# Maxima of chunk 0 a group further ahead, v and turned tiles copied first, chunk 1's split among first-pass units

## The edit

`MAX_DONE` of chunk 0 goes from 1 to 0 and `MAX_TURN` from 2 to 1; `split_max` stands ahead of `causal` on GpSimd. `EARLY` goes from 28 units to 36, `EARLIEST` from 4 to 8. ScalarE copies v tiles 0 to 3 and the turned tiles 4 and 5 ahead of `middle` of pair 0, and v tiles 4 to 7 ahead of `high` of pair 3. TensorE makes v tiles 4 to 7 ahead of the first unit instead of one after every fourth. VectorE does `rest` of pair 0 ahead of two normalizations, and spreads `rest` and `low` of pairs 2 and 3 over the first 16 units.

```diff
-MAX_DONE = [1, 5]
-MAX_TURN = [2, 6]
+MAX_DONE = [0, 5]
+MAX_TURN = [1, 6]
-EARLY = UNITS + 12
-EARLIEST = 4
+EARLY = 2 * UNITS + 4
+EARLIEST = 8
 def units_until(n):
-    knots = [(0, EARLY)] + [(WORK[STEPS.index((a, MAX_DONE[a // NG]))], (a + 2) * UNITS) for a in range(NA - 1)]
+    knots = [(0, EARLY)] + [(WORK[STEPS.index((a, MAX_DONE[a // NG]))], (a + 2) * UNITS) for a in range(1, NA - 1)]
...
 # GpSimd
                 for a, s in STEPS:
-                    causal(l, a, s)
                     if s == MAX_DONE[a // NG] and a + 1 < NA:
                         split_max(l, a + 1)
+                    causal(l, a, s)
                     if s == MAX_TURN[a // NG] and a + 1 < NA:
                         store_max(l, a + 1)
...
 # ScalarE
                 high(l, 0)
-                copy_v(l, 0)
-                copy_v(l, 1)
-                middle(l, 0)
-                copy_v(l, 2)
-                copy_v(l, 3)
-                high(l, 1)
+                for t in range(CT):
+                    copy_v(l, t)
                 copy_side_xT(l, 4)
                 copy_side_xT(l, 5)
-                middle(l, 1)
+                middle(l, 0)
                 copy_side_xT(l, 6)
                 copy_side_xT(l, 7)
+                high(l, 1)
+                middle(l, 1)
                 high(l, 2)
+                for t in range(CT, NT):
+                    copy_v(l, t)
+                high(l, 3)
                 middle(l, 2)
-                high(l, 3)
-                copy_v(l, 4)
                 middle(l, 3)
-                for t in range(5, NT):
-                    copy_v(l, t)
...
 # VectorE
                 rope_products(l, 1)
+                rest(l, 0)
                 normalize(2 * l, 6)
                 normalize(2 * l, 7)
-                rest(l, 0)
                 low(l, 0)
                 rest(l, 1)
                 low(l, 1)
                 rope_products(l, 2)
                 rope_products(l, 3)
-                rest(l, 2)
-                low(l, 2)
-                rest(l, 3)
...
-                for w in range(4):
+                for w in range(0, 4):
+                    pass1_unit(l, w)
+                rest(l, 2)
+                for w in range(4, 8):
+                    pass1_unit(l, w)
+                low(l, 2)
+                for w in range(8, 12):
+                    pass1_unit(l, w)
+                rest(l, 3)
+                for w in range(12, UNITS):
                     pass1_unit(l, w)
                 low(l, 3)
-                for w in range(4, EARLY):
+                for w in range(UNITS, EARLY):
                     pass1_unit(l, w)
...
 # TensorE
+                for t in range(CT, NT):
+                    side_v(l, t)
                 for w in range(UNITS):
                     pass1_unit(l, w)
-                    if w % CT == CT - 1:
-                        side_v(l, CT + w // CT)
```

## What the kernel has to compute

```python
x = x + attn_a(layernorm(x)); x = x + ffn(layernorm(x))   # layer 0
x = x + attn_b(layernorm(x)); x = x + ffn(layernorm(x))   # layer 1
# attention
q, k, v = proj(Wq), proj(Wk), proj(Wv)         # 16 heads of 16
q, k = rope(q), rope(k)
scores = where(causal, -inf, q @ k.T / 4)      # 1024 x 1024 for each head
out = softmax(scores) @ v
y = out @ Wo.T        # attn_a; attn_b has its own orientation
# ffn: 16 experts, the top 2 of each token, plus a shared expert
```

## Baseline

| what | value |
|---|---|
| median of 3 runs | 656.6 us (655.86 to 657.95) |
| the profiled execution | 657.42 us, its span 655.7 us |
| mean granted TensorE clock | 0.884 of full speed |
| TensorE busy | 531.2 us, 81% |
| VectorE busy | 349.0 us, 53% |
| ScalarE busy | 285.1 us, 43% |
| GpSimd busy | 203.0 us, 31% |

### Profiler output for the unedited kernel

How to read it: one execution, slowest core, us unless ns; L and a number is a source line. 1 busy time by engine, 2 the same in 40 slices (tenths; PEclk the granted TensorE clock), 3 DMA queues, 4 the chain that set the end, 5 groups by cost and what they waited for, 6 DMA issues and landing times. The chain is left out here.

```text
span 655.7 us, 8716 instructions
## 1 busy us (share of the span) xinstructions
PE 531.2 (81%) x2717; PEld 254.6 (39%) x2717; DVE 349.0 (53%) x909; ACT 285.1 (43%) x626; POOL 203.0 (31%) x403
## 2 busy tenths in 40 slices
PE   7657778788998988899884567777899989779993
PEld 4323222233332244477642232222333422536773
DVE  3767456576781047222486863565786700672226
ACT  3322453456767643253012234534667676323320
POOL 5331332222312113575331212322213211236740
PEclk7787676799999998899975876877999999989998
DMA  7267230000321463222503760000003413702325
GB/s 265 72 214 222 74 129 2 0 2 10 109 86 31 133 180 116 64 87 73 162 17 108 228 201 29 1 2 2 1 21 97 116 43 91 223 8 80 104 70 192
DMA packets 44838, 60.06 MB, mean 92 GB/s; under 512 B 6718, under 2 KB 38302, under 8 KB 44793
## 3 DMA queue, kind: packets, MB, share of 16 engines
q1 hardware_dynamic: 40936, 50.63, 24.9%
q0 software_dynamic: 3584, 8.36, 4.0%
q10 hardware_dynamic: 272, 0.52, 0.2%
HBM read 43.57 MB, written 15.73 MB: 90 GB/s over the span
## 5 line engine op out<-in xcount | busy, mean ns | idle before, releaser
L914 DVE CUSTOM_DVE_ANT_0 dump<-banks,mask 128x256 bf16<-128x256 f32 (+7 forms) x256 | 181.2, 755 | 100.8 <-PE banks L1186 93.5
L698 ACT ACTIVATE probs<-banks 128x512 f32<-128x512 f32 (+3 forms) x384 | 177.3, 489 | 121.1 <-PE banks L1208 117.1
L1208 PE MATMUL banks<-arena 99*128 99x512 bf16 (+3 forms) x384 | 124.8, 356 | 20.6 <-DMA arena<-shift_T 6.7
L1186 PE MATMUL banks<-arena 96*128 96x512 bf16 (+3 forms) x384 | 107.4, 373 | 31.1 <-DVE rowmax L914 27.6
L555 POOL TENSOR_SCALAR_AFFINE_SELECT probs<-probs 128x256 f32<-128x256 f32 x128 | 52.1, 407 | 190.8 <-ACT probs L698 190.7
L1208 PEld LDWEIGHTS banks<-arena 99*128 99x128 bf16 x384 | 37.6, 103 | 137.3 <-ACT probs L698 84.2
L1221 PE MATMUL banks<-probs,arena 128*17 128x512 f32 (+3 forms) x768 | 90.5, 546 | 0.3
L1186 PEld LDWEIGHTS banks<-arena 96*128 96x128 bf16 x384 | 36.7, 106 | 71.8 <-DVE rowmax L914 46.8
L1494 PE MATMUL banks<-arena,work_all 128*128 128x352 f32 x128 | 43.3, 461 | 0.5 <-ACT work_all L807 0.5
L923 DVE RECIPROCAL recip<-banks 128x16 f32<-128x16 f32 x16 | 4.1, 255 | 72.9 <-PE banks L1228 72.9
L1110 DVE TENSOR_TENSOR probs<-work_all,banks 128x176 f32<-128x176 f32 x32 | 10.8, 338 | 58.7 <-ACT work_all L814 58.7
(11 more groups left out here) (132 smaller groups left out, 646.6 us busy)
## 6 DMA issues: line engine op xcount, KB each, us to landing
arena<-wgu_dram SPq DMA_DIRECT2D x32, 352.0 KB
part_dram<-parts_all SPq DMA_DIRECT2D x24, 256.0 KB, 2.7
arena<-part_dram SPq DMA_DIRECT2D x32, 192.0 KB, 3.0
arena<-wdown_dram SPq DMA_DIRECT2D x32, 176.0 KB
arena<-part_dram SPq DMA_DIRECT2D x32, 128.0 KB, 2.8
probs<-y_dram SPq DMA_DIRECT2D x16, 256.0 KB, 5.0
arena<-part_dram SPq DMA_DIRECT2D x32, 64.0 KB, 2.6
y_dram<-work_all SPq DMA_DIRECT2D x8, 256.0 KB, 3.1
```

The costliest lines, as they stand in the source:

```text
L698: nc.scalar.activation(probs(n, j)[:, 0, 0:width], bank(step_bank(u))[:, 0:width], ACT.Exp, scale=HD ** -0.5).then_inc(s2_read, 1)
L914: nc.vector.tensor_tensor_reduce(out=dump[:, n % 2, 0:keys], in0=span(l, w), in1=mask[:, S - keys:S], scale=1.0, scalar=NEG, op0=ALU.add, ...
L1186: last = nc.tensor.matmul(span(l, w)[:, first:first + width], qk_st[0:SR, g, 0, c, j, t % CT * P:(t % CT + 1) * P], qk_st[0:SR, g, 1, firs ...
L1208: nc.tensor.matmul(bank(step_bank(u))[:, 0:width], qk_st[0:SA, g, 1, kt // CT, j, kt % CT * P:(kt % CT + 1) * P], qk_st[0:SA, g, 0, c, j, ...
```

## Expected

The prediction took the kernel to be bound by hand-overs between engines, not by one busy engine. From 656.6 us it subtracted 10 (turns' waits), 2 (stored maxima) and 1 (starts), giving 643.6 us, range 634 to 653.

## Measured

The kernel now needs 6.1% less time.

The changed kernel takes 617.17 us (median of 4 runs, 614.4 to 619.49) against 657.28 us for the kernel before beside it (median of 4, 655.86 to 658.15): a ratio of 0.939, with a 95% interval of 0.9347 to 0.9433. That is 40 us less. The prediction was 643.6 us with a range of 634 to 653; the direction was right, the size was a third of what came.

The account below looks back on a forecast made before the run.

Parts of the forecast that it names:

- The split's order on GpSimd: Chunk 0's second pass: GpSimd splits maxima after unfinished masking, so TensorE idles; 16.5 us in nine waits over the kernel.
- Two thirds of the turns' waits removed, 10 us: Eight chunk-0 turns carry about 15 us of waits on the split; two thirds counted as removed, 10 us.
- 2 us for the stored maxima: TensorE's short waits for the stored maxima, like the 0.88 us at 79.72, go too: 2 us.
- 1 us for the starts: Layer starts: pair 2 multiplied up to 4 us earlier, against 3.7 us of split pieces and v products; 0.5 us per layer.
- The eight early units only move work: Eight further units before step 0 fill part of the 2.16 us wait at 63.84 and otherwise only move work.
- The way to slower: VectorE, loaded with extra pieces and units, starts second passes about 5 us later; chunk 1 waits anew; 661 us, chance 0.07.

## Looking back

### Why the forecast found the waits and had a third of the size

**Main cause.** Of the 40 us, 35 us come from chunk 0's second pass. There TensorE waited in every group on GpSimd's split of the next group's row maxima, 7.5 us a layer, and for the turned maxima's DMA, 3.2 us in layer 0 and 3.5 us in layer 1; and TensorE's clock ran at its lower level for about half of the time. The change took the waits away, and more than half of that slow time went with them: TensorE's time outside its busy spans fell by 18.9 us and its busy time by 16.0 us. With only the maxima part of the change (split and turn one step earlier, split ahead of the masking, more early units) the kernel took 622.97 us instead of 656.72, 33.8 us less; with only the start's new order it took 647.51 us, 9.2 us less.

**The split's order on GpSimd: right.** The forecast said that the split stands behind a masking that ScalarE has yet to release, and that TensorE idles at the turn meanwhile. Moving the split ahead of that masking, and nothing else, took 18.6 us off (638.15 us) and brought the waits at chunk 0's turns from 15.0 to 2.3 us.

**Two thirds of the turns' waits removed, 10 us: too small.** The forecast counted 10 of 15 us at chunk 0's turns; all 15.0 us went, and over the whole kernel the waits on the split fell from 16.5 us to 0.2 us. The margin that the forecast doubted, a step of about 3 us against 1.6 us of split, was enough, as no turn inside chunk 0 of the changed kernel has an idle gap on the split.

**2 us for the stored maxima: too small.** The 6.7 us of these waits are all gone. 3.5 us of them (2.16 and 1.31) stood ahead of each layer's first step, where eight more early units now fill the time; with 28 early units 2.3 and 1.7 us remained. The others, 3.3 us, stood between groups, and a store issued one step earlier ended them: with split, turn and store a step earlier and 28 early units none of them was left, while with only the order on GpSimd changed 6.5 us of the 6.7 stayed.

**No term for TensorE's clock: the step that failed.** The sum took the removed waits as the whole gain, and the busy time as fixed. In chunk 0 the removed waits, 15.0 and 6.7 us, less 2.8 us by which TensorE's other idle time grew, come to 18.9 us; another 16.0 us came off TensorE's busy time for nearly the same work. The mean granted clock rose from 0.73 to 0.91 in layer 0 and from 0.77 to 0.81 in layer 1. The clock has two levels, 1.2 and 2.4 GHz, so a mean of 0.73 over 75.38 us is 40.7 us at the lower one (twice 0.27 of the stage), and 0.91 over 55.63 us is 10.0 us. In layer 1, whose mean rose by only 0.04 while the stage got shorter, the same working gives 34.9 and 23.1 us. What a level costs stands in the rows: one product of 99x512 took 0.58 us at the lower one (63.84) and 0.39 us at the upper one (79.72). In the kernel before, layer 0's chunk 0 began at the lower level, and the clock fell three more times. Three of the turns' waits stood at 84.7 to 86.9, 102.7 to 103.9 and 123.5 to 125.4 us; the clock fell at about 87.5, 104.6 and 125.1 us, and TensorE was busy for nine tenths of each slow stretch before it rose again. The first two of them, with the fast stretches ahead of them:

```profile
77.29:87.53 10.24, 6.85 (x53) 2.56 (x53) 6.10 (x28) 5.82 (x14) 5.06 (x14) 1.00 0.31 102
87.53:94.35 6.82, 6.36 (x29) 1.84 (x30) 1.76 (x7) 2.85 (x9) 1.78 (x4) 0.50 0.48 163
94.35:104.59 10.24, 6.77 (x46) 2.15 (x43) 8.15 (x24) 4.95 (x11) 3.20 (x10) 1.00 0.00 0
104.59:118.24 13.65, 12.76 (x49) 3.38 (x50) 7.39 (x14) 4.05 (x12) 2.57 (x6) 0.50 0.01 2
```

In the changed kernel layer 0's chunk 0 has no such fall, only the slow start up to 68.7 us; layer 1's has one, at about 389.5 us, though no wait on the split or the stored maxima was left there. That the clock itself costs time, and does not only go along with it, was shown by putting 16 matmuls that nobody reads ahead of each of chunk 0's turns in the kernel before: the turns still waited for the split, the granted clock of chunk 0 rose to 0.97 and 0.88, and the kernel took 644.99 us, 11.7 us less than before. In layer 0 all of its gain was busy time (59.53 to 50.16 us), with TensorE outside its busy spans for 15.89 us as against 15.85, and in that stage the clock did not fall once after the first filling. A part of this gain came from an earlier rise of the clock, ahead of the first filling, whose cause is open. How the change's gain divides between waiting and clock is an account of one profile each (18.9 and 16.0 us), not a separate experiment: on top of the early split, the same filling moved the clock by 0.09 and the time not at all (637.76 against 638.15 us).

The Trainium skill, on the page "TensorE: Matmul & The Clock Gate", section "Loop structure matters more than you think", says that the loop nest decides whether matmuls stay at the fast clock. The trace agrees: the 306 and 304 matmuls of layer 0's chunk 0 ran at 0.73 in one order of the work and at 0.91 in the other.

**1 us for the starts: too small.** The forecast set the v products and three split pieces among the units against 4 us of an earlier product. In the changed kernel TensorE's 4.04 us of idle time before turning later tiles is 1.44 us, and pair 2 is multiplied from 26.61 us instead of 31.84. In the kernel before, VectorE spent 43.08 to 48.75 us on pieces of chunk 1's split before its first unit; now these stand among the units, and VectorE starts its units at 40.35 us instead of 48.75. That outweighs the 3.7 us of pieces; the first step of the second pass comes 4.9 us earlier in layer 0, and the stretch ahead of layer 1's is 2.0 us shorter. With the start's new order alone the kernel was 9.2 us faster; which of its moves counts most was not tried.

**The eight early units only move work: right.** With 28 early units instead of 36, and the rest of the maxima part, the kernel took 623.59 us against 622.97. The 2.16 us wait ahead of the first step, which the forecast said they would fill in part, is gone with 36 and is 2.31 us with 28, and with 28 the first turn in each chunk 0 still waits 1.35 us for the split; yet the time is the same.

**The way to slower did not happen.** It feared later second passes and new waits of TensorE on VectorE. The second pass starts earlier. The waits on VectorE's maxima in chunk 0 did grow, but only from 3.7 to 5.4 us in layer 0 and from 3.8 to 4.3 us in layer 1, and chunk 1, where the heavy units were feared, kept its length (94.23 us before in both layers, 93.53 and 94.67 us after).

Put together by the two profiles: 18.9 us less outside TensorE's busy spans in chunk 0, 16.0 us less inside them, 6.9 us at the two starts and 0.3 us in chunk 1 make 42.1 us; the last stage gave 1.9 us back, at a clock of 0.93 instead of 0.96, and why it did was not tried. That is the 40.2 us of the spans.

### What to carry to other kernels

Where one engine's program has both a side job that is released late (a masking) and a short hand-over that another engine waits for, try the hand-over first: here two operations exchanged gave 18.6 us. When waits are taken out of a stage whose granted clock is below 1, add a term for the busy time that speeds up, besides the waits themselves; in chunk 0 it was nearly as large (16.0 beside 18.9 us). If such a wait can't be removed, unread matmuls in it may pay (11.7 us here); once most of the wait was gone they brought nothing that could be measured (637.76 against 638.15 us).

### What the runs showed of the hardware

In layer 0's chunk 0 of the kernel before, the clock fell to its lower level three times, although TensorE's longest single wait on another engine or a DMA was 2.2 us; the stage's mean was 0.73, with TensorE busy 79% of it. The same stage of the changed kernel, 86% busy and with no such wait over 0.8 us, held 0.91, and all of its slow time stood at its start. That isn't the whole account of the clock: layer 1's stage of the changed kernel, 87% busy and with no such wait over 1.4 us, held only 0.81 and had one more fall, and what set it off is open. With 16 small matmuls ahead of each of four waits, layer 0's stage held 0.97 although TensorE was outside its busy spans for as long as before (15.89 against 15.85 us).
